# Decay products of a state scan: contracting all 128 rows with masked ratios, and leaving out the unread products

## The edit

The finished ratios of a half are copied four times by ScalarE, each time multiplied by a column of ones and zeros that keeps the 32 partitions of one group of four states. A decay product then contracts all 128 partitions with one of these copies, where it contracted 32. The padding matmuls are gone. Each half's first four units wait for their own copy. The first half's copies stand among the copies of the block before in ScalarE's order, the second half's stand together.

```diff
-        decay = sb("decay", [P, D + 8])
+        decay = sb("decay", [P, D + 12])
...
-        ratio_parts = [view(A_rounded, at, [P, HALF]) for at in (3584, 14848)]
+        ratio_parts = view(A_rounded, 3584, [P, HALF])
+        group_parts = [[view(A_rounded, at, [P, HALF]) for at in places]
+                       for places in ((12288, 12800, 13312, 13824), (14848, 15360, 15872, 2048))]
...
+        group_of = [decay[:, D + 8 + j:D + 9 + j] for j in range(4)]
...
-            PADDING = {19: 1, 21: 1, 22: 3, 23: 2, 26: 2, 27: 2, 28: 2, 29: 2, 30: 1, 31: 3}
-
-            def padding(o, times):
-
-                for _ in range(times):
-                    mm(o, decay_pick[:, 0, 0:P], decay_pick[:, 0:2, :].rearrange("p q d -> p (q d)"),
-                       start=True, stop=True)
-
             def decays(n):
 
                 q, half, j = scan_unit(n)
-                if n % 16 == 0:
-                    pe.wait_ge(sem("s_ratio"), 2 * half + 2)
+                if n % 16 < 4:
+                    pe.wait_ge(sem("s_spread"), 8 * half + 5 + j)
...
-                    padding(bank[m % 4][:, :], PADDING.get(n, 0))
-                    mm(bank[m % 4][:, :], decay_pick[32 * j:32 * j + 32, q, c * P:(c + 1) * P],
-                       ratio_parts[half][32 * j:32 * j + 32, :], start=True, stop=True).then_inc(sem("s_uT"), 1)
+                    mm(bank[m % 4][:, :], decay_pick[:, q, c * P:(c + 1) * P], group_parts[half][j],
+                       start=True, stop=True).then_inc(sem("s_uT"), 1)
...
+            def parts_of_group(half, j):
+
+                act.wait_ge(sem("s_ratio"), 2 * half + 2)
+                af(group_parts[half][j], ratio_parts.bitcast(f32), ACT.Copy, scale=group_of[j]
                    ).then_inc(sem("s_spread"), 1)
...
             high_of_ratios(0)
             high_of_mixed(4)
+            parts_of_group(0, 0)
+            parts_of_group(0, 1)
             high_of_mixed(5)
+            parts_of_group(0, 2)
+            parts_of_group(0, 3)
             spread_out(6)
             high_of_mixed(6)
             spread_out(7)
...
             high_of_ratios(1)
+            for j in range(4):
+                parts_of_group(1, j)
             ropes_out(0, 1)
...
+    flags += [(group == j).astype(f) for j in range(4)]
```

More of the change, by code:

```diff
@@ L1002, in steps_by_state @@
             def steps_by_state(half):
-                pe.wait_ge(sem("s_spread"), 4 * half + 1)
+                pe.wait_ge(sem("s_spread"), 8 * half + 1)
                 for i in range(4):
@@ L1010, in inverses_by_state @@
             def inverses_by_state(half):
-                pe.wait_ge(sem("s_spread"), 4 * half + 2)
+                pe.wait_ge(sem("s_spread"), 8 * half + 2)
                 for i in range(4):
@@ L1712, in ratios @@
                 dve.wait_ge(sem("s_turned"), 2 * half + 2)
-                dve.wait_ge(sem("s_spread"), 4 * half + 3)
+                dve.wait_ge(sem("s_spread"), 8 * half + 3)
                 earlier, inverse = (v.rearrange("p (b t) -> p b t", b=2) for v in
@@ L1718, in parts_of_ratios @@
             def parts_of_ratios(half):
-                dve.wait_ge(sem("s_spread"), 4 * half + 4)
-                both = ratio_parts[half]
+                dve.wait_ge(sem("s_spread"), 8 * half + 4)
+                both = ratio_parts
                 stt(both, ratio.rearrange("p b t -> p (b t)"), low_r, both.bitcast(f32), ALU.mult, ALU.add
@@ L2214, in high_of_ratios @@
                 act.wait_ge(sem("s_ratio"), 2 * half + 1)
-                af(ratio_parts[half], ratio.rearrange("p b t -> p (b t)"), ACT.Copy, scale=high_r
+                af(ratio_parts, ratio.rearrange("p b t -> p (b t)"), ACT.Copy, scale=high_r
+                   ).then_inc(sem("s_spread"), 1)
+            def parts_of_group(half, j):
+                act.wait_ge(sem("s_ratio"), 2 * half + 2)
+                af(group_parts[half][j], ratio_parts.bitcast(f32), ACT.Copy, scale=group_of[j]
                    ).then_inc(sem("s_spread"), 1)
```

## The computation

```python
def _L1_attn_ref(x, proj_in_w, proj_in_b, proj_out_w, proj_out_b, A, B_w, C_w, D_param):
    x_proj = x @ proj_in_w.T + proj_in_b
    delta = jax.nn.softplus(x_proj @ B_w.T)
    sigA = jax.nn.sigmoid(A)

    def step(h, inp):
        x_t, d_t = inp
        h = h * sigA + x_t[:, :, None] * d_t[:, None, :]
        y_t = h.sum(axis=1) @ C_w.T + D_param * x_t
        return (h, y_t)
    ...
x = _layernorm(x + _L0_ffn_ref(...))     # the block before: a mixture of low-rank heads
x = _layernorm(x + _L1_attn_ref(...))
x = _layernorm(x + _L1_xattn_ref(...))   # the block after: attention with 16 heads
x = _layernorm(x + _L1_ffn_ref(...))     # experts
```

## The kernel as it stood

| | before |
|---|---|
| median of 3 runs | 690.54 us (689.34 to 693.17) |
| profiled execution, its own time | 689.54 us |
| its span | 687.7 us |
| TensorE busy | 655.6 us (95%) |
| VectorE busy | 476.9 us (69%) |
| ScalarE busy | 336.5 us (49%) |
| GpSimd busy | 317.2 us (46%) |
| scans on VectorE (L1735), 64 | 73.9 us, 1201 ns each |
| decay products on TensorE (L1038), 64 | 27.5 us, 487 ns each |

### Profiler output for the unedited kernel

The page is one execution under the profiler, slowest core; times in us unless marked ns, Lnnn a source line. Parts: engine busy times, 40 slices in busy tenths (PEclk is TensorE's granted clock), DMA queues, the critical chain, the costliest instruction groups (busy, mean ns, idle before and its releaser), DMA issues.

```text
span 687.7 us, 12427 instructions
## 1 busy us (share of the span) xinstructions
PE 655.6 (95%) x4430; PEld 499.3 (73%) x4430; DVE 476.9 (69%) x1059; ACT 336.5 (49%) x767; POOL 317.2 (46%) x426
## 2 busy tenths in 40 slices
PE   8989989999999979998999999999999999999995
PEld 6856667868766425457787888876578888888884
DVE  6577668867539975897786977876374666666656
ACT  4656536363352530315888888885442222222224
POOL 5326624401214623234677676676334444444421
PEclk9999999999999966999999999999999999999998
DMA  7000007000101100000101131100202111111001
GB/s 263 4 3 2 2 2 306 4 0 2 47 0 48 46 0 0 1 1 2 31 24 31 27 96 29 26 24 1 69 24 70 47 47 46 47 47 47 0 1 62
DMA packets 15949, 26.30 MB, mean 38 GB/s; under 512 B 3792, under 2 KB 10672, under 8 KB 15504
## 3 DMA queue, kind: packets, MB, share of 16 engines
q1 hardware_dynamic: 15600, 25.24, 11.4%
q10 hardware_dynamic: 288, 0.26, 0.1%
HBM read 20.90 MB, written 1.05 MB: 32 GB/s over the span
## 4 chain that ended last, share of the span: by engine, by line
PE 78%; DVE 13%; ACT 3%; issue 3%; POOL 1%; DMA 1%; SPq 1%; POOLq 0%; DVEq 0%; ACTq 0%
PE psum L523 40%; PE psum L1248 5%; PE psum L1259 4%; PE psum L584 4%; DVE A L1735 3%; PE psum L1038 2%; PE psum L639 2%; PE psum L1047 2%; PE psum L681 2%; DVE A L1533 2%; PE psum L1023 1%; PE psum L645 1%; PE psum L1064 1%; PE psum L861 1%; DVE A_rounded L1610 1%
## 5 line engine op out<-in xcount | busy, mean ns | idle before, releaser
L523 PE MATMUL psum<-parts 128*128 128x512 f32 (+2 forms) x1407 | 246.2, 329 | 3.5 <-ACT A L2250 2.7
L523 PEld LDWEIGHTS psum<-parts 128*128 128x128 f32 (+1 forms) x1407 | 212.2, 190 | 33.1 <-issue 4.0
L2365 ACT ACTIVATE A<-psum 128x512 f32<-128x512 f32 x44 | 26.3, 598 | 115.3 <-PE psum L523 115.2
L1989 ACT ACTIVATE probs<-probs,neg_max 128x256 f32<-128x256 f32 x128 | 63.8, 500 | 34.9 <-DVE neg_max L1472 34.5
L1865 DVE TENSOR_TENSOR A<-A,psum 128x512 f32<-128x512 f32 x44 | 30.1, 687 | 70.6 <-ACT A L2365 58.4
L1735 DVE TENSOR_TENSOR_SCAN A<-psum,A 128x512 f32<-128x512 f32 x64 | 73.9, 1201 | 2.7 <-PE psum L1038 2.6
L2452 POOL TENSOR_SCALAR probs<-probs,row_rec 128x256 f32<-128x256 f32 x128 | 62.1, 502 | 23.6 <-DVE row_rec L1481 20.5
L1472 DVE CUSTOM_DVE_ANT_0 probs<-psum,ctxT 128x256 f32<-128x256 f32 x128 | 48.7, 417 | 30.7 <-PE psum L523 30.3
L523 PE MATMUL psum<-parts,A_rounded 128*128 128x256 f32 x372 | 56.0, 284 | 0.0
L523 PEld LDWEIGHTS psum<-parts,A_rounded 128*128 128x128 f32 x372 | 49.1, 190 | 1.8 <-issue 1.5
L1903 DVE TENSOR_TENSOR parts<-A,parts 128x512 fp32r<-128x512 f32 x44 | 48.9, 1111 | 0.1
(11 more groups left out here) (298 smaller groups left out, 1245.6 us busy)
## 6 DMA issues: line engine op xcount, KB each, us to landing
A<-in_experts SPq DMA_DIRECT2D x12, 384.0 KB, 3.0
C<-in_experts SPq DMA_DIRECT2D x10, 384.0 KB, 2.9
C<-parts_plain SPq DMA_DIRECT2D x108, 32.0 KB, 1.9
A<-in_w_o SPq DMA_DIRECT2D x1, 2048.0 KB, 12.4
x_tok<-in_x_tok SPq DMA_DIRECT2D x1, 1024.0 KB, 7.1
ctxT<-in_ctxT SPq DMA_DIRECT2D x1, 1024.0 KB, 8.8
A<-in_w_uqT SPq DMA_DIRECT2D x1, 768.0 KB, 6.5
out<-x_tok SPq DMA_DIRECT2D x6, 128.0 KB, 1.8
```

Of the source, the lines that this page charges most:

```text
L523: ins = mm(o, left[l], right[r], start=first and n == 0, stop=last and n == 2, skip_group_check=True)
L1989: last = af(slot, scores, ACT.Exp, scale=-1.0, bias=neg_max[:, u % RING[n], j:j + 1], accum_out=row_sum[:, u % RING[n], j:j + 1])
```

## Timing with the edit

Run time went down by 1.5%.

| | before | after |
|---|---|---|
| median beside each other | 691.34 us (4 runs, 689.34 to 693.17) | 680.78 us (4 runs, 680.23 to 681.17) |
| ratio, 95% interval | | 0.9847 [0.9817, 0.9878] |
| profiled execution, its span | 687.7 us | 679.4 us |
| TensorE busy | 655.6 us | 638.5 us |
| scans (64) | 73.9 us | 73.6 us |

The changed kernel is faster by 1.5%. Ratios here are of fast executions alone, without the few more than 1.5% above the fastest of their kernel, so they differ a little from those of the medians. The kernel before took anything from 681.85 to 693.57 us in the 52 executions of this study, and its time follows its mean granted clock: 16 executions at 0.987 or 0.988 took 681.85 to 683.69 us, 23 at 0.970 to 0.980 took 687.14 to 691.54.

The account below looks back on a forecast made before the run. VectorE was taken to bound the kernel where the change acts, TensorE only at half clock or where VectorE needs its results. The terms 2.6 - 2.0 - 3.0 + 1.5 gave about -1 us: 689.6 us, within 685.5 to 694.5.

Parts of the forecast that it names:

- the clock's term: Half 1, clock at half from about 246 to 266 us: products on all rows bring it back earlier, 3 us off.
- The copies, charged with 2.6 us: Eight added ScalarE passes delay VectorE's multiplication and scans by 1.9 us in half 0, and half 1 by 0.7 us.
- The 0.7 us for half 1: One added ScalarE pass lies between half 1's ratios and its first product: 0.7 us more.
- The padding, credited with 2.0 us: 38 padding matmuls removed: 1.5 us off ahead of the query products, where VectorE idles 2.04 us, 0.5 us at other gaps.
- The fall without padding, charged with 1.5 us: From 276 us the padding held the full clock; without it one short fall was expected, 1.5 us more.

## Afterwards

### Why the prediction was wrong

I forecast 689.6 us, about 1 us of gain, within 685.5 to 694.5; the changed kernel took 680.78 and 679.10 us beside two sets of runs of the kernel before, ratios of 0.9847 [0.9817, 0.9878] and 0.9900 [0.9855, 0.9944]. The direction was right, the size was not. The step that failed is the clock's term: I credited full rows with an earlier return of the clock worth 3 us, in half 1 alone. In the runs the rows are worth about 10 us, in both halves; the clock did come back earlier, but it is only a part of that. (The 64 scans run in two halves of the tokens, half 0 from about 204 us, half 1 from about 250.) The 1.5% of the first set is partly the draw: the four executions of the kernel before in it, 689.34 to 693.17 us, lie in the upper part of the 681.85 to 693.57 that this kernel takes.

**The main cause is the height of the decay products.** With every product contracting 32 rows again, and the copies, the order and the missing padding of the changed kernel left as they are, the gain was gone: 689.44 us, 1.0043 [1.0000, 1.0087] of the kernel before. With all rows and the padding back it stood: 679.82 us, 0.9904 [0.9865, 0.9943]. With 32 rows, the copies and the padding it was gone as well: 691.27 us, 1.0053 [1.0009, 1.0098]. So the rows are worth about 10 us (1.0053 against 0.9904 with padding, in one set of runs; 1.0043 against 0.9900 without it, from two sets; of some 687), the whole gain and the price of the copies besides.

**How the rows pay: the clock.** TensorE's granted clock falls to half (1.2 GHz) around the start of half 1 in every trace, between 240.4 and 250.2 us. From half 1's first decay product it took 5.7 to 9.1 us to come back in the four traces with all of half 1's products on 128 rows, against 15.8 to 16.1 us in the three with 32 rows; the whole stretch at half took 6.8 to 13.7 us against 20.5 to 30.6. (Where only the first six products were on 128 rows it took 5.9 us from the first of them, but 20.5 us in all.) In the profiled pair this brought the first output sums from 267.00 to 263.52 us, VectorE's wait for them from 4.42 to 0.97 us; the span ended 8.3 us earlier (687.7 against 679.4). By the mean clocks of whole executions, an estimate, 4 to 5 us of the 7.5 between the medians with all rows and padding (679.82) and before (687.33) are the clock, and about 3 us remain where both had nearly the same one. The Trainium skill, "TensorE: Matmul & The Clock Gate", Part 1, says that the clock is gated by default and that activity releases it. The trace before agrees in part: the clock fell at 246.2 us, with TensorE busy for 6.74 of the 10 us from 240 to 250, and came back at 266.7, with TensorE recorded as busy throughout from 255 on. But it fell again at 270.1 although TensorE was recorded as busy for 1.00 of each us from 266 to 270, among others with products of 32 rows.

**How the rows pay: no change of height between products.** At the full clock, a pair of decay products between full-height products costs 0.65 us on the chain with 32 rows and 0.46 us with 128, and the four matmuls next to it take 1.72 us instead of 1.91. The difference is the length of one weight load (0.19 us): in the trace a full-height load behind a product of 32 rows begins only with its own matmul, and behind one of 128 rows 0.23 us ahead of it. In half 0, from 219 to 240 us, TensorE's chain is 1.26 us shorter in all, nearly all of it at such changes. The Trainium skill, "TensorE: Matmul & The Clock Gate", "Step-by-step: what each phase is for", says that TensorE pulls a weight load ahead of running matmuls where the row groups don't conflict or the load goes to the background buffer; here the load was ahead of its matmul behind products of 128 rows (233.11 against 233.34 us) and not behind one of 32 rows (232.73 for both). My sum had no term for this. The products' own durations give little hint of it (491 ns with 32 rows and 498 with 128 at the median, 487 and 530 in the mean); it stands in the weight loads and in the products beside them.

**The copies, charged with 2.6 us: the delay was right, its passing on to the end was wrong.** In half 0 the multiplication that the copies hold up did come 1.9 us later against the ratios, the amount I had worked out, and 1.25 us later in the span, and the scans with it (215.98 against 214.71 us at VectorE's first addition to the tokens). At 240.50 against 240.47 us it was made up: from 219 to 240 us TensorE is the chain, and it was 1.26 us shorter (20.15 us against 21.41) by the missing changes of height. I had said that VectorE's scans bound that stretch nearly without a gap; the chain ran through TensorE, in the trace of the kernel before already. With 32 rows and the copies TensorE's chain stays long: it starts 1.61 us later than before (220.65 against 219.04) and is 1.62 us late at 241.63 (before, 240.01). There the copies did cost: 691.27 us, 1.0053 [1.0009, 1.0098], that is 0.6 to 6.7 us, in which the 2.6 lie. The 0.7 us for half 1 was there: 10.07 us from its ratios to the first weighing of the output sums, against 9.31.

**The padding, credited with 2.0 us: not seen.** Padded or not, with full rows the time is the same within the intervals, 0.9904 [0.9865, 0.9943] and 0.9900 [0.9855, 0.9944] of the kernel before, which by themselves would still leave room for 2 us. But the wait from which I took them did not depend on the padding. The 2.04 us for which VectorE waited ahead of the query products are gone in both, and with 32 rows and no padding VectorE waited 2.96 us there: the full rows cleared that wait, not the missing padding.

**The clock, credited with 3 us in half 1: the term that was mis-sized.** In the profiled pair 5.8 us were gained by 269 us (268.87 against 274.69 at the second pair of output sums), nearly all from two waits of VectorE, 4.42 to 0.97 us and 2.26 to nothing; I had credited half of the first and a part of a later one. Between the two weighings the profiled pair gained 8.18 us (44.80 against 52.98). And half 0 was put at nothing: with rows in half 1 alone the kernel took 684.74 us, 0.9978 [0.9943, 1.0012], which against the 0.9904 with all rows and padding leaves some 5 us to the rows of half 0, a rough figure by these intervals. The trace before, in which half 0 lost the clock only at its end, showed nothing of that; four other traces with 32 rows there took 49 to 56 us for that half, one of them with 17 us at half clock, those with 128 rows 46 to 48.

**The fall without padding, charged with 1.5 us: it came and cost little.** The changed kernel's clock was at half from 273.2 to 280.0 us and again from 293.7 to 297.1, and VectorE was busy for 5.00 of 5.00 us from 275 to 280. Between the weighings it took 44.80 and 43.71 us in two traces, with padding 43.72, so 1.1 us more or nothing.

What stays open: whether the clock follows the rows in use or something else that a product of 128 rows brings, and how the 5 us of half 0 divide between the clock and the changes of height. Neither was run by itself.

### What to carry to other kernels

Try contracting over the full height where the rest of the rows can be masked with zeros, if the products stand among full-height ones: here they took hardly longer at the median (498 against 491 ns), kept the weight loads ahead of their matmuls, and the clock came back sooner. Make-work matmuls that are there to hold the clock may then go: with full rows the time was the same without them. And before charging a delay to the end, look in the chain of waits for the engine that sets the stretch behind it: here a late start was made up where the change had shortened that engine's work by 1.26 us, and passed on where it had not. Where a kernel's time follows its clock, as here from 681.85 to 693.57 us, compare many executions and not one trace.

### What the runs showed of the hardware that was not expected

- Granted clock: with half 1's decay products on 128 rows it was back 5.7 to 9.1 us after the first of them (four traces), with 32 rows after 15.8 to 16.1 us (three traces), though the two kinds of product last nearly the same (498 and 491 ns at the median).
- A change between 32 and 128 rows costs about 0.19 us each way at the full clock, the length of one weight load; on the chain of waits it shows in the pair of products (0.65 against 0.46 us) and as much in their neighbours (1.91 against 1.72 us for four matmuls).
- Ten executions lay between 686.11 and 694.40 us with 32 rows, the copies and no padding, and between 677.68 and 681.33 us with 128 rows and the padding.
- Without padding the changed kernel had a lower mean granted clock (0.980 to 0.985) than with it (0.988 to 0.992) at about the same time (679.10 and 679.82 us, beside different sets of runs): its later falls lie where VectorE is the pace.
